# One layer of a vision transformer on one core: order of the first shift transfers, place of the turnings, queue of the token tiles

## The chip, the cores and the metric

The kernel runs on one core of one Trainium2 chip. Its time is the device time of one execution in microseconds (us). TensorE (PE) multiplies matrices, VectorE (DVE) and ScalarE (ACT) work on elements, GpSimd (POOL) helps, and SyncE (SP) mostly issues transfers. Each engine runs its own instructions in order and waits on semaphores for the others; a transfer is issued from an engine's queue and carried out by 16 DMA engines.

## What is computed

Four images of 224 x 224 pixels become 4 x 3136 tokens of 192 values, and these go through attention and a feed-forward part.

```python
def reference(x, L0_tok_W, ..., L0_ffn_alpha_a2):
    h = tokens(x)                          # patches of 4x4x4 pixels times W, plus bias and position
    h = h + attention(layernorm(h))
    h = h + ffn(layernorm(h))
    return h

    # attention, 12 heads of 16, per image
    scores = jnp.einsum('bhid,bhjd->bhij', q, k) / jnp.sqrt(HEAD_DIM)
    scores = scores + _chebyshev_bias(alphas, s, dtype)[None]
    probs = jax.nn.softmax(scores, axis=-1)
    ctx = jnp.einsum('bhij,bhjd->bhid', probs, v)

    # feed-forward, 192 -> 768 -> 192, with weights and activations rounded to -8..7
    x1 = jnp.einsum('bsd,hd->bsh', _quant_act(x0, alpha_a1), _quant_w(w1, alpha_w1))
    x1 = jnp.clip(jax.nn.gelu(x1 * alpha_w1 * alpha_a1.mean() + b1, approximate=False), -10.0, 10.0)
    x2 = jnp.einsum('bsh,dh->bsd', _quant_act(x1, alpha_a2), _quant_w(w2, alpha_w2))
    x2 = x2 * alpha_w2 * alpha_a2.mean() + b2
```

## The kernel before

It has three phases, one after the other, in three blocks of their own.

**Token phase** (`token_phase`). The 12544 tokens are cut into 28 units of 448. For a unit u: `front` multiplies the patches `pat_sb` into `tok_ps`; VectorE adds the position rows `pe_sb` (`tokens`), normalises, and TensorE turns the result (`turn`); three products with the query and key weights follow into `qk_ps` (L400, L402), and the values into `v_ps` (L370, L372). ScalarE casts each `qk_ps` into a high bf16 part (L575), VectorE takes the remainder (L504), ScalarE casts that (L571), GpSimd takes the rest (L630). ScalarE ends its part of a unit by copying `v_ps` (L615). From unit 10 on, 308 tiles of scores of the first group are computed between these products, and VectorE takes their maxima (L513). TensorE's and VectorE's code for unit u makes the tokens of unit u + 1.

Inputs of a unit are `pat_sb` (112 KB) and `pe_sb` (336 KB), in two buffers each. SyncE issues them (L252, L253) two units ahead, in front of the stores of a unit: `h_scratch`, three times `qk_scratch` (each waits for GpSimd), `v_scratch` (waits for ScalarE's copy). In the same queue stand, behind the stores of some units, loads for attention: the bias rows of `Z` and `B` behind unit 5, product rows of `Z` and `B` behind units 7 to 9, rows of `A` and `B` behind units 12 to 23.

**Attention phase** (`attention_phase`). 12 groups n, each of one image and four heads (`GROUP`). A group has 175 steps (`STEPS`): 7 query tiles `it` of 448, and for each 25 chunks k of 128 keys. In a step TensorE computes the transposed scores of four heads (`st_ps`, L828), ScalarE exponentiates them (L923), and TensorE multiplies the step before's with `V` into `o_ps` (L837, eight records a step). Softmax needs a maximum for each query row in advance: so each step also computes four tiles of scores of the next group (`s_ps`, L818, a ring of three banks, `SB`), and VectorE takes each tile's maximum (L941), 700 tiles for a group. They run 336 tiles (`LEAD`) ahead of the group's own start.

The maxima are used in three portions of query rows (`PORTIONS`: chunks 0 to 10, 11 to 17, 18 to 24). When a portion's last tile has been read, VectorE computes its shift (`shifts`: L957, L961, L964, L966). It must be turned from a column into rows: TensorE does this into a bank of the same ring (`turn`, L845), VectorE copies it to `shift_rows` (`turned_rows`, L972), and SyncE carries it by eight transfers into rows of `A` (`shift_load`, L779), which the scores contract over. `turns` is a list of places, in tiles of the group: the turning stands at the head of the step of that place, and `PER_STEP` (4) is the number of tiles in a step. TensorE waits for a portion's rows (`shift_in`) at query tile 0, 3 or 5.

For the very first portion the maxima come from the token phase. TensorE computes 28 leading tiles first (`first`), turning after four of them. SyncE, at the phase's start, issues 24 transfers for the third buffers (`load_bias_keys`, `load_bias`) and two into `V[1]` (`load_values`), and then `shift_load(0, 0, 0)`.

**Feed-forward phase** (`ffn_phase`): context and h are read back, normalised, quantised and multiplied.

Of the kernel before, what the change touches and what calls it, by code (L numbers as in the profile page):

```python
# [18 lines left out]
PATCH_LEN = CHANNELS * PATCH * PATCH  # L19
# [6 lines left out]
TILE = 448  # L26
TILES = TOKENS // TILE
UNITS = BATCH * TILES
# [119 lines left out]
def token_phase(nc, pat, wt, pe, wqk, wv, bias_r, alphas, key_rows, h_d, qk_d, v_d, g_d, kb_d, A, B, V0, row_max, neg_const, ident_b):  # L148
# [7 lines left out]
    with ExitStack() as ctx:  # L156
# [89 lines left out]
        def _(sp):  # L246
            def load(u):
                p = u % 2
                if u >= 2:
                    sp.wait_ge(tok_ready, u - 1)  # L250
                    sp.wait_ge(h_done, u - 1)
                sp.dma_start(pat_sb[0:PATCH_LEN, p, :], pat["x"][:, u * TILE:(u + 1) * TILE]).then_inc(tile_in[p], 16)  # L252
                sp.dma_start(pe_sb[:, p, :, :], pe_rows[u % TILES]).then_inc(tile_in[p], 16)  # L253

# [26 lines left out]
            sp.dma_start(kb_f, key_rows).then_inc(bias_in, 16)  # L281

            for u in range(UNITS):
                if u + 2 < UNITS:
                    load(u + 2)
                store(u)
                if u == 3:
                    sp.wait_ge(kb_cast, 1)
# [274 lines left out]
        def _(act):  # L563
# [21 lines left out]
            def turned(u):  # L585
# [3 lines left out]
                nc.scalar.copy(xt[:, p, 0, :], xt_ps[:, 0, 0:TILE]).then_inc(xt_copied, 1)  # L589
                nc.scalar.copy(xt[0:K1, p, 1, :], xt_ps[0:K1, 1, 0:TILE]).then_inc(xt_copied, 1)  # L590

            def body(u):
                p, more = u % 2, u + 1 < UNITS
                if u >= 2:
                    act.wait_ge(*stored(qk_out, u - 2, QK_TILES))
                    act.wait_ge(*stored(v_out, u - 2, 1))
                if u == 0:
                    act.wait_ge(bias_in, 32)
                    nc.scalar.copy(kb_b, kb_f).then_inc(kb_cast, 1)
                for t in bias_tiles(u):  # L600
                    bias_hi(t)
                split_hi(u, 0)
                if more:
                    front(u + 1)
                split_hi(u, 1)
                split_mid(u, 0)
                split_hi(u, 2)
                split_mid(u, 1)
                for t in bias_tiles(u):
                    bias_mid(t)  # L610
                split_mid(u, 2)
                if more:
                    turned(u + 1)
                act.wait_ge(v_ready, u + 1)
                nc.scalar.copy(v_sb[:, p, :, :, 0:HEAD_DIM].rearrange("q (a b) h w -> q a (b h) w", a=2),  # L615
                               v_ps[0:SUB, :, 0:2 * HIDDEN].rearrange("q a (c w) -> q a c w", w=HEAD_DIM)).then_inc(v_copied, 1)
# [21 lines left out]
def attention_phase(nc, qk_d, v_d, g_d, kb_d, ctx_d, A01, B01, V0, row_max0, neg_const, ident):  # L638
# [11 lines left out]
    LEAD = FIRST + ROUND  # L650


    turns = sorted([(hi * ROUND - LEAD + MAXES * (hi * ROUND <= LEAD) + PER_STEP, int(hi * ROUND <= LEAD), p)
                    for p, (_, hi) in enumerate(PORTIONS)])
    assert [e for _, e, _ in turns] == [0] * (len(PORTIONS) - 1) + [1]
    PLACES = MAXES + len(turns)
# [17 lines left out]
    with ExitStack() as ctx:  # L674
# [78 lines left out]
        def _(sp):  # L753
# [10 lines left out]
                        load_queries(sp, A[g], qk_d, g, s, n, bass.ds(b * TILES, TILES), qk_in[g])  # L764
                        load_keys(sp, B[g], qk_d, g, s, n, bass.ds(b * TILES, TILES), qk_in[g])

            load_bias_keys(sp, B[2], kb_d, range(SETS), bias_in)
            load_bias(sp, A[2], g_d, 2, range(SETS), bias_in)
            load_values(sp, V[1], v_d, 1, 0, v_in[1])

            def shift_load(n, g, p):
                hold(sp, passed, rows_done, index(n, p) + 1)
                lo, hi = PORTIONS[p]
# [24 lines left out]
                            shift_load(n + later, (g + later) % GROUPS, p)  # L798
                    store(b, g, n, it)

            groups(sp, lambda: shift_load(0, 0, 0), body)
            sp.wait_ge(ctx_out, 16 * GROUPS * BATCH * TILES + 16)

        @block.tensor
# [126 lines left out]
        def _(dve):  # L931
# [50 lines left out]
            def body(b, g, n, left):  # L982
                done, limit = 0, MAXES if left else MAXES - LEAD
                for at, later, p in turns:
                    if left or not later:
                        x = at + len([y for y, *_ in turns if y < at])
                        tiles(b, g, n, range(done, min(at - PER_STEP, limit)))
                        shifts((g + later) % GROUPS, n + later, p)
                        tiles(b, g, n, range(min(at - PER_STEP, limit), min(at, limit)))
                        turned_rows(bank(g, x), n + later, p)  # L990
                        done = at
                tiles(b, g, n, range(done, limit))
# [555 lines left out]
```

## Time and profile before

| | us |
|---|---|
| three runs: median, lowest, highest | 5459.32, 5450.77, 5468.80 |
| the profiled execution: time, span | 5467.3, 5465.4 |
| token phase, about | 0 to 485 |
| attention phase, about | 486 to 5108 |
| feed-forward phase, about | 5110 to 5465 |

The page lists busy time by engine and the costliest groups of instructions; the views of the trace list single instructions in order of time, the idle time before them and what ended it. A row's time is that of one execution under the profiler. Busy shares are means over the three phases, whose limits differ. TensorE's granted clock is given as a share of 2.4 GHz; 0.5 is 1.2 GHz.

### The profile page before, as it was taken

Reading aid. Unit: us, or ns where it says so; the run is one execution under the profiler, and the core shown is the slowest. Engines: PE = TensorE matmul, PEld = TensorE weight load, DVE = VectorE, ACT = ScalarE, POOL = GpSimd, SP = SyncE. Lnnn points to the kernel's source line nnn. Section 1 sums busy time; section 2 is a strip of 40 time slices with the busy share of each in tenths; the row PEclk is TensorE's granted clock in tenths of the full one; section 3 lists DMA queues with packets and bytes.
Section 4 is the critical chain, followed back from the end, with each engine's and each line's share of the span. In section 5 each row is a group of like instructions: output and inputs, shape, how many; then the busy total and the mean of one; then the engine's idle time right before and its main releaser. Section 6 shows DMA issues by size and latency. Waiting matters only on the chain. (4 is left out here: it accounts for less than half of the span.)

```text
span 5465.4 us, 110097 instructions
## 1 busy us (share of the span) xinstructions
PE 5202.0 (95%) x44960; PEld 2137.4 (39%) x44960; DVE 5005.0 (92%) x9733; ACT 4033.4 (74%) x4877; POOL 202.1 (4%) x157
## 2 busy tenths in 40 slices
PE   8787999999999999999999999999999999999667
PEld 5453333333333333333333333333333333332345
DVE  4698999999999999999999999999999999992388
ACT  3233777777787777777777777877877777778469
POOL 2111000000000000000000000000000000000222
PEclk8998999999999999999999999999999999999778
DMA  5576003003003003011030030030030000000531
GB/s 153 166 188 129 15 7 46 7 5 48 5 6 47 6 5 48 5 25 28 7 46 6 5 48 5 6 46 7 5 48 5 7 5 6 5 7 5 152 101 49
DMA packets 196836, 206.25 MB, mean 38 GB/s; under 512 B 59375, under 2 KB 174706, under 8 KB 196270
## 3 DMA queue, kind: packets, MB, share of 16 engines
q1 hardware_dynamic: 192754, 189.67, 16.6%
q10 hardware_dynamic: 3584, 9.64, 0.6%
q8 instruction: 350, 5.73, 0.5%
q14 instruction: 148, 1.21, 0.1%
HBM read 119.39 MB, written 79.23 MB: 36 GB/s over the span
## 5 line engine op out<-in xcount | busy, mean ns | idle before, releaser
L941 DVE TENSOR_REDUCE tile_max<-s_ps 128x1 f32<-128x512 f32 (+1 forms) x8092 | 4344.3, 613 | 76.3 <-PE s_ps L818 69.6
L923 ACT ACTIVATE P<-st_ps 128x896 f32<-128x896 f32 x4200 | 3623.6, 914 | 948.7 <-PE st_ps L828 946.5
L828 PE MATMUL st_ps<-A,B 64*128 64x448 bf16 x16800 | 2114.3, 349 | 6.7 <-ACT P L923 0.2
L837 PE MATMUL o_ps<-P,V 128*17 128x448 f32 x16800 | 1986.9, 545 | 4.8 <-ACT P L923 4.8
L818 PE MATMUL s_ps<-B,A 63*128 63x512 bf16 (+1 forms) x8092 | 1727.0, 356 | 52.9 <-DVE tile_max L941 32.5
L818 PEld LDWEIGHTS s_ps<-B,A 63*128 63x128 bf16 x8092 | 573.2, 93 | 1751.3 <-DVE tile_max L941 1506.4
L828 PEld LDWEIGHTS st_ps<-A,B 64*128 64x128 bf16 x16800 | 1021.5, 94 | 470.4 <-ACT P L923 172.6
L837 PEld LDWEIGHTS o_ps<-P,V 128*17 128x17 f32 x16800 | 278.0, 95 | 665.7 <-issue 649.4
L1283 POOL TENSOR_TENSOR h<-h,att 112x768 f32 (+1 forms) x28 | 50.6, 1808 | 4699.1 <-DVE att L1196 4680.5
L513 DVE TENSOR_REDUCE tile_max<-s_ps 128x1 f32<-128x448 f32 x308 | 174.7, 616 | 43.4 <-PE s_ps L381 43.4
L1192 DVE RECIPROCAL rec<-c_ps 112x48 f32<-112x48 f32 x28 | 12.7, 454 | 195.9 <-PE c_ps L1135 193.0
L575 ACT CAST parts<-qk_ps 128x448 bf16<-128x448 f32 x84 | 44.4, 529 | 175.0 <-PE qk_ps L402 174.9
L1325 PE MATMUL f_ps<-xqt,w1t 96*128 96x448 bf16 x336 | 89.9, 388 | 41.8 <-ACT act_sb L1417 37.3
L1135 PE MATMUL c_ps<-ident_f,cx 128*112 128x128 f32 x336 | 67.0, 381 | 58.4 <-DMA cx<-ctx_scratch 58.3
L381 PE MATMUL s_ps<-B,Z 128*128 128x448 bf16 x308 | 97.3, 366 | 19.7 <-DVE tile_max L513 19.1
L400 PE MATMUL qk_ps<-xt,wqk_sb 128*128 128x448 f32 x168 | 91.8, 631 | 24.9 <-DVE rest L504 24.8
L1417 ACT ACTIVATE act_sb<-f_ps,b,s 128x448 f32<-128x448 f32 x168 | 107.6, 749 | 0.2
L630 POOL TENSOR_TENSOR parts<-rest,parts 128x448 bf16<-128x448 f32 x84 | 87.1, 1040 | 379.6 <-ACT parts L571 379.5
L1245 ACT COPY moments<-mv 112x8 f32 (+1 forms) x28 | 5.5, 197 | 120.0 <-DVE mv L1209 120.0
L402 PE MATMUL qk_ps<-xt,wqk_sb 65*128 65x448 f32 x168 | 88.8, 613 | 0.0
L1135 PEld LDWEIGHTS c_ps<-ident_f,cx 128*112 128x112 f32 x336 | 59.0, 191 | 66.9 <-issue 37.0
L1426 ACT ACTIVATE act_sb<-act_sb,magic,inv_a 128x1344 f32<-128x1344 f32 x56 | 82.3, 1533 | 0.0
(122 smaller groups left out, 1512.9 us busy)
## 6 DMA issues: line engine op xcount, KB each, us to landing
qk_scratch<-parts SPq DMA_DIRECT2D x84, 336.0 KB, 2.2
B<-qk_scratch SPq DMA_DIRECT2D x288, 98.0 KB, 8.7
A<-qk_scratch SPq DMA_DIRECT2D x288, 98.0 KB, 7.8
ctx_scratch<-ctx_sb SPq DMA_DIRECT2D x84, 224.0 KB, 1.9
cx<-ctx_scratch SPq DMA_DIRECT2D x28, 672.0 KB, 5.5
v_scratch<-v_sb SPq DMA_DIRECT2D x28, 357.0 KB, 3.6
V<-v_scratch SPq DMA_DIRECT2D x12, 816.0 KB, 14.2
pe_sb<-in_pe SPq DMA_DIRECT2D x28, 336.0 KB, 4.7
```

What stands on the lines that cost most here:

```text
L381: nc.tensor.matmul(s_ps[:, t % 2, 0:TILE], Z[:, r, e, k * CHUNK:(k + 1) * CHUNK], B[0][:, r, 0, m * TILE:(m + 1) * TILE], start=True, stop ...
L400: nc.tensor.matmul(qk_ps[:, bank, 0:TILE], wqk_sb[:, 0, m * 128:(m + 1) * 128], xt[:, p, 0, :], start=True, stop=False)
L402: nc.tensor.matmul(qk_ps[:, bank, 0:TILE], wqk_sb[0:K1 + 1, 1, m * 128:(m + 1) * 128], xt[0:K1 + 1, p, 1, :], start=False, stop=True).then ...
L513: nc.vector.reduce_max(tile_max[:, t:t + 1], s_ps[:, t % 2, 0:TILE], axis=AX.X).then_inc(s_read, 1)
L818: nc.tensor.matmul(s_ps[:, bk, 0:width], A[g][at, r, 0, k * CHUNK:(k + 1) * CHUNK], B[g][at, r, 0, first:first + width], start=True, stop= ...
L828: return nc.tensor.matmul(st_ps[:, r, e, 0:TILE], B[g][at, r, s, k * CHUNK:(k + 1) * CHUNK], A[g][at, r, s, it * TILE:(it + 1) * TILE], st ...
L837: mm = nc.tensor.matmul(o_ps[32 * h:32 * h + VW, 0:TILE], V[g][:, k, h, :], P[:, (g + step) % PB, h // 2, h % 2, :], start=(k == 0), stop= ...
L923: nc.scalar.activation(P[:, (g + step) % PB, r, :, :], st_ps[:, r, :, 0:TILE], ACT.Exp).then_inc(p_done, 1)
L941: nc.vector.reduce_max(tile_max[p][:, e, r, k - PORTIONS[p][0], m:m + 1], s_ps[:, bk, 0:width], axis=AX.X).then_inc(s_read, 1)
L1135: mm = nc.tensor.transpose(c_ps[0:SUB, p, s, g * 128:(g + 1) * 128], cx[:, p, g, s * SUB:(s + 1) * SUB], ident[:])
L1325: mm = nc.tensor.matmul(f_ps[:, m % FB, 0:TILE], w1t[:, c, m * 128:(m + 1) * 128], xqt[:, c, :], start=(c == 0), stop=(c == 1))
L1417: nc.scalar.activation(act_sb[:, u % 2, m, :], f_ps[:, m % FB, 0:TILE], ACT.Gelu, bias=b1[:, m:m + 1], scale=s1[:, m:m + 1]).then_inc(S["g ...
```

## The change

Three edits, none of which alters what is computed.

1. In attention, SyncE issues the first portion's eight shift transfers before the 26 transfers for third buffers and `V[1]`.
2. A turning stands eight tiles behind the portion's last tile, not four; the shift itself stays where it was. So the places are 176, 372 and 680 instead of 172, 368 and 676.
3. From unit 2 on, the token phase's `pat_sb` and `pe_sb` are issued from ScalarE's queue, at the head of its unit u for unit u + 2, with the same two waits.

```diff
@@ token phase, sync
             def load(u):
                 p = u % 2
-                if u >= 2:
-                    sp.wait_ge(tok_ready, u - 1)
-                    sp.wait_ge(h_done, u - 1)
                 sp.dma_start(pat_sb[0:PATCH_LEN, p, :], pat["x"][:, u * TILE:(u + 1) * TILE]).then_inc(tile_in[p], 16)
                 sp.dma_start(pe_sb[:, p, :, :], pe_rows[u % TILES]).then_inc(tile_in[p], 16)
...
             for u in range(UNITS):
-                if u + 2 < UNITS:
-                    load(u + 2)
                 store(u)
@@ token phase, scalar
+            def load(u):
+
+                p = u % 2
+                act.wait_ge(tok_ready, u - 1)
+                act.dma_start(pat_sb[0:PATCH_LEN, p, :], pat["x"][:, u * TILE:(u + 1) * TILE]).then_inc(tile_in[p], 16)
+                act.wait_ge(h_done, u - 1)
+                act.dma_start(pe_sb[:, p, :, :], pe_rows[u % TILES]).then_inc(tile_in[p], 16)
+
             def body(u):
                 p, more = u % 2, u + 1 < UNITS
+                if u + 2 < UNITS:
+                    load(u + 2)
@@ attention phase
-    turns = sorted([(hi * ROUND - LEAD + MAXES * (hi * ROUND <= LEAD) + PER_STEP, int(hi * ROUND <= LEAD), p)
+    BEHIND = 2 * PER_STEP
+    turns = sorted([(hi * ROUND - LEAD + MAXES * (hi * ROUND <= LEAD) + BEHIND, int(hi * ROUND <= LEAD), p)
                     for p, (_, hi) in enumerate(PORTIONS)])
@@ attention phase, sync
-            load_bias_keys(sp, B[2], kb_d, range(SETS), bias_in)
-            load_bias(sp, A[2], g_d, 2, range(SETS), bias_in)
-            load_values(sp, V[1], v_d, 1, 0, v_in[1])
...
-            groups(sp, lambda: shift_load(0, 0, 0), body)
+            def first():
+                shift_load(0, 0, 0)
+                load_bias_keys(sp, B[2], kb_d, range(SETS), bias_in)
+                load_bias(sp, A[2], g_d, 2, range(SETS), bias_in)
+                load_values(sp, V[1], v_d, 1, 0, v_in[1])
+
+            groups(sp, first, body)
@@ attention phase, vector
-                        tiles(b, g, n, range(done, min(at - PER_STEP, limit)))
+                        tiles(b, g, n, range(done, min(at - BEHIND, limit)))
                         shifts((g + later) % GROUPS, n + later, p)
-                        tiles(b, g, n, range(min(at - PER_STEP, limit), min(at, limit)))
+                        tiles(b, g, n, range(min(at - BEHIND, limit), min(at, limit)))
                         turned_rows(bank(g, x), n + later, p)
```

**The start of attention on SyncE's queue.** Names are destination<-source. Before:

```order
L263 DMA v_scratch<-v_sb 112x4x204
L156 UNCONDITIONAL_BRANCH
L752 UNCONDITIONAL_BRANCH
L108 DMA B<-kb_scratch 16x3136 x8
L86 DMA A<-g_scratch 5x2x3136 x6
L100 DMA A<-g_scratch 1x2x3136 x2
L86 DMA A<-g_scratch 4x2x3136 x6
L100 DMA A<-g_scratch 2x2x3136 x2
L142 DMA V<-v_scratch 128x24x68
L144 DMA V<-v_scratch 64x68
L779 DMA A<-shift_rows 1x11x128 x8
L122 DMA A<-qk_scratch 16x7x448 x4
```

and now:

```order
L260 DMA v_scratch<-v_sb 112x4x204
L156 UNCONDITIONAL_BRANCH
L758 UNCONDITIONAL_BRANCH
L781 DMA A<-shift_rows 1x11x128 x8
L108 DMA B<-kb_scratch 16x3136 x8
L86 DMA A<-g_scratch 5x2x3136 x6
L100 DMA A<-g_scratch 1x2x3136 x2
L86 DMA A<-g_scratch 4x2x3136 x6
L100 DMA A<-g_scratch 2x2x3136 x2
L142 DMA V<-v_scratch 128x24x68
L144 DMA V<-v_scratch 64x68
L122 DMA A<-qk_scratch 16x7x448 x4
```

The eight shift transfers moved from behind the 26 others to the front of them; the group's loads (L122) follow in both.

**A turning on VectorE** (the first one inside a group; `tile_max` reads are counted together). Before:

```order
L941 TENSOR_REDUCE tile_max<-s_ps 128x1 x192
L957 TENSOR_REDUCE row_max<-tile_max 128x28
L961 TENSOR_TENSOR neg<-neg_const,row_max 128x28
L964 CAST shift<-neg 128x28
L966 TENSOR_TENSOR shift<-neg,shift 128x28
L941 TENSOR_REDUCE tile_max<-s_ps 128x1 x4
L972 COPY shift_rows<-s_ps 28x256
L941 TENSOR_REDUCE tile_max<-s_ps 128x1 x192
```

and now (the lines of the phase stand 8 further down):

```order
L949 TENSOR_REDUCE tile_max<-s_ps 128x1 x192
L965 TENSOR_REDUCE row_max<-tile_max 128x28
L969 TENSOR_TENSOR neg<-neg_const,row_max 128x28
L972 CAST shift<-neg 128x28
L974 TENSOR_TENSOR shift<-neg,shift 128x28
L949 TENSOR_REDUCE tile_max<-s_ps 128x1 x8
L980 COPY shift_rows<-s_ps 28x256
L949 TENSOR_REDUCE tile_max<-s_ps 128x1 x188
```

The four instructions of the shift stand where they stood, behind 192 reads; the copy of the turned rows stands behind eight more reads instead of four.

**The same turning on TensorE**, from the step before the old place. Before:

```order
L818 MATMUL s_ps<-B,A 128x288
L818 MATMUL s_ps<-B,A 128x512
L828 MATMUL st_ps<-A,B 128x448 x8
L818 MATMUL s_ps<-B,A 128x512 x2
L837 MATMUL o_ps<-P,V 17x448 x4
L845 MATMUL s_ps<-ident_b,shift 100x128 x2
L818 MATMUL s_ps<-B,A 128x288
L818 MATMUL s_ps<-B,A 128x512
L828 MATMUL st_ps<-A,B 128x448 x8
L818 MATMUL s_ps<-B,A 128x512 x2
L837 MATMUL o_ps<-P,V 17x448 x4
```

and now:

```order
L826 MATMUL s_ps<-B,A 128x288
L826 MATMUL s_ps<-B,A 128x512
L836 MATMUL st_ps<-A,B 128x448 x8
L826 MATMUL s_ps<-B,A 128x512 x2
L845 MATMUL o_ps<-P,V 17x448 x4
L826 MATMUL s_ps<-B,A 128x288
L826 MATMUL s_ps<-B,A 128x512
L836 MATMUL st_ps<-A,B 128x448 x8
L826 MATMUL s_ps<-B,A 128x512 x2
L845 MATMUL o_ps<-P,V 17x448 x4
L853 MATMUL s_ps<-ident_b,shift 100x128 x2
L826 MATMUL s_ps<-B,A 128x288
```

The turning (two transposes of `shift`) moved behind one more full step.

**Unit 6 of the token phase**, SyncE's queue from the loads behind unit 5's stores on. Before:

```order
L263 DMA v_scratch<-v_sb 112x4x204
L86 DMA Z<-g_scratch 5x2x3136 x6
L108 DMA B<-kb_scratch 16x3136 x4
L252 DMA pat_sb<-in_x 64x448
L253 DMA pe_sb<-in_pe 112x768
L258 DMA h_scratch<-h_sb 112x768
```

and now, with ScalarE's queue from unit 5's V copy on below it:

```order
L260 DMA v_scratch<-v_sb 112x4x204
L86 DMA Z<-g_scratch 5x2x3136 x6
L108 DMA B<-kb_scratch 16x3136 x4
L255 DMA h_scratch<-h_sb 112x768
L258 DMA qk_scratch<-parts 128x1344 x3
```

```order
L620 COPY v_sb<-v_ps 112x48x16
L591 DMA pat_sb<-in_x 64x448
L593 DMA pe_sb<-in_pe 112x768
L570 CAST parts<-qk_ps 128x448
L562 ACTIVATE sd<-ve 112x4
L570 CAST parts<-qk_ps 128x448
```

The two loads for unit 8 left SyncE's queue, where ten loads of `Z` and `B` stood ahead of them, and stand on ScalarE's behind a V copy and ahead of a cast of `qk_ps`.

## Rows read from the trace of the kernel before

**Rows 1.** The page: engine, busy us (share of the span), instructions.

```profile
PE 5202.0 (95%) x44960; PEld 2137.4 (39%) x44960; DVE 5005.0 (92%) x9733; ACT 4033.4 (74%) x4877; POOL 202.1 (4%) x157
```

**Rows 2.** Stretches: length; busy PE, PEld, DVE, ACT, POOL; clock, DMA share, GB/s.

```profile
501.60:515.00 13.40, 0.06 (x1) 0.00 (x1) 1.02 (x2) 0.00 (x0) 0.00 (x0) 0.50 0.26 44
520.00:600.00 80.00, 80.00 (x748) 30.77 (x740) 79.22 (x149) 64.28 (x77) 0.00 (x0) 1.00 0.52 66
```

**Rows 3.** Timeline, start of attention: start, us, engine, line, [idle before, what ended it].

```profile
489.34 0.27 DVE L972 COPY shift_rows<-s_ps 44x256 bf16<-44x256 bf16 x1
...
496.37 11.08 SPq L144 DMA_DIRECT2D V<-v_scratch  x1
...
500.69 0.97 PE L818 MATMUL s_ps<-B,A 63*128 63x512 bf16 x2 [0.18 <-DVE tile_max L941]
...
507.57 6.30 SPq L779 DMA_DIRECT2D A<-shift_rows  x8
...
515.00 0.61 PE L818 MATMUL s_ps<-B,A 63*128 63x288 bf16 x2 [13.34 <-DMA A<-shift_rows]
```

**Rows 4.** Timeline, SyncE and TensorE at the end of the first group.

```profile
887.08 6.64 SPq L779 DMA_DIRECT2D A<-shift_rows  x8
...
901.16 0.39 PE L818 MATMUL s_ps<-B,A 63*128 63x288 bf16 x2
```

**Rows 5.** Timeline, TensorE and VectorE around the first turning of a group.

```profile
601.76 0.95 PE L837 MATMUL o_ps<-P,V 128*17 128x448 f32 x8
...
603.94 0.95 PE L837 MATMUL o_ps<-P,V 128*17 128x448 f32 x8
...
606.02 0.95 PE L837 MATMUL o_ps<-P,V 128*17 128x448 f32 x8
...
607.45 0.36 DVE L957 TENSOR_REDUCE row_max<-tile_max 128x28 f32<-128x196 f32 x1
...
608.38 2.25 DVE L941 TENSOR_REDUCE tile_max<-s_ps 128x1 f32<-128x288 f32 x4
...
608.89 0.39 PE L818 MATMUL s_ps<-B,A 63*128 63x512 bf16 x1 [0.72 <-DVE tile_max L941]
609.20 0.95 PE L837 MATMUL o_ps<-P,V 128*17 128x448 f32 x8
610.08 0.31 PE L845 MATMUL s_ps<-ident_b,shift 128*100 128x128 bf16 x2
...
611.97 0.94 PE L837 MATMUL o_ps<-P,V 128*17 128x448 f32 x8
```

**Rows 6.** Waits (us, times, longest), and the longest in the timeline.

```profile
PE tok_xt_ps L335 <- DMA pe_sb<-in_pe: 10.2, 4, 5.7
...
131.17 0.66 PE L335 MATMUL tok_xt_ps<-wt_sb,pat_sb 65*112 65x192 f32 x1 [5.69 <-DMA pe_sb<-in_pe]
```

**Rows 7.** Timeline of SyncE's queue, the load for unit 8.

```profile
121.79 0.48 SPq L252 DMA_DIRECT2D pat_sb<-in_x  x1
122.31 0.58 SPq L253 DMA_DIRECT2D pe_sb<-in_pe  x1
```

**Rows 8.** Timeline of ScalarE around its start of unit 6.

```profile
115.63 0.80 ACT L615 COPY v_sb<-v_ps 112x768 f32<-112x768 f32 x1 [0.35 <-PE v_ps L372]
118.57 0.53 ACT L575 CAST parts<-qk_ps 128x448 bf16<-128x448 f32 x1 [2.14 <-PE qk_ps L402]
```

**Rows 9.** Instructions of line 253: durations in ns, min/median/max.

```profile
L253 SPq DMA_DIRECT2D pe_sb<-in_pe x28: 567/584/2507, 1.4 to 436.2; - x28
```

**Rows 10.** Stretches of the token phase, columns as in rows 2.

```profile
125.40:131.20 5.80, 0.11 (x2) 0.03 (x1) 0.00 (x0) 0.80 (x1) 0.19 (x1) 0.85 0.99 303
131.20:148.00 16.80, 16.80 (x44) 11.38 (x45) 5.85 (x18) 4.15 (x9) 3.06 (x3) 0.54 0.39 142
148.00:158.90 10.90, 9.71 (x47) 6.77 (x45) 6.30 (x18) 5.92 (x11) 3.19 (x3) 1.00 0.86 186
```

## The prediction

> **What bounds the kernel now.** The profiled execution took 5467.3 us, its span is 5465.4 us, and the three runs shown have a median of 5459.32 us. The profiled one is 8 us over that median: its sum is made against 5467.3, and what it saves is then taken off 5459.3.
>
> I began with the page's busy times [rows 1]: TensorE 95%, VectorE 92%. That is an average over three phases, so the stretches come next [rows 2]. In an undisturbed stretch of attention TensorE is busy 80.00 us of 80 and VectorE 79.22: TensorE sets the pace, VectorE is 1% short of it. Only what gives TensorE back time counts there. The exception is the start of attention: from 501.6 to 515.0 us TensorE is busy 0.06 us and VectorE 1.02. In the token phase neither engine is full, so there the waits of TensorE are read one at a time, and which input ended each.
>
> **Part 1, first shift rows ahead of the other loads.** In the timeline of that hole [rows 3] the shift rows are in SBUF at 489.34 + 0.27 = 489.6 us. TensorE ends its 28 leading tile scores at 500.69 + 0.97 = 501.66. But SyncE is still issuing, last a transfer into V that holds its queue for 11.08 us, so the eight row transfers begin at 507.57, take 6.30 to issue, and TensorE goes on at 515.00, 1.1 us after the last issue ended. That wait is the row's 13.34 us.
>
> After the change SyncE waits for the rows at once and issues them from 489.7 on. With the 6.30 us of this row, or the 6.64 us of a later set [rows 4], plus 1.1 to land, they are in at 497.5, 4 us before TensorE has finished its leading tiles. The wait then goes whole. Next late is VectorE: it still reads leading tiles (its 1.02 us in the hole), so TensorE's second body tile waits for a bank, some 0.4 us. I take 13.3 - 0.4 = **12.9 us**, between 11 and 14: the clock stands at 0.50, the 1.2 GHz level, all through the hole and the leading tiles, and TensorE's busy stretch after it starts at that level too, as it does now, with a stretch of it that may differ by a few us.
>
> What is moved back: 26 issues for the key rows, bias rows and V of later groups. They begin at about 496 instead of 486 and end at 517 to 518; the loads behind them move from 514 to 518. The first one that anybody reads is needed when the next group begins, at 901.16 [rows 4], some 380 us later, so they are hidden. SyncE's new wait at 486 holds only these.
>
> **Part 2, turning eight tiles behind.** The order rows show what moves: on VectorE the four instructions of the shift stay right behind the portion's last tile, the copy of the turned rows comes 8 reads later instead of 4, and TensorE's turning comes one step later. There are 35 turnings in the body. The timeline of one [rows 5]: from one `o_ps` group to the next is a step; an ordinary one takes 603.94 - 601.76 = 2.18 us, the two with a turning 611.97 - 606.02 = 5.95, 1.6 us more than two ordinary ones. Of this TensorE idles 0.72 at the fourth tile, since VectorE works on the shift from 607.45 to 608.38 before it frees a bank. This chain doesn't move, so this part stays. Of the second step, 611.97 - 609.20 = 2.77 us, 0.59 are beyond an ordinary one: the turning itself (0.31), and a wait in the ring of three banks, of which the turning takes one.
>
> Does an ordinary step between let VectorE catch up? An ordinary step costs TensorE 2.18 us, and VectorE does 1% less work than that, so it gains 0.02 us on TensorE in it. The turning then meets the ring in the same state. I take **0**. Bounds: it gains at most what the second step has beyond the turning's own 0.31 us, 0.28 x 35 = 10 us; it loses at most as much again if the ring comes out worse.
>
> It also gives the next group's first rows one step less. Now the eight issues end at 887.08 + 6.64 = 893.7 and land about 1.1 later; TensorE begins the group at 901.16 [rows 4], 6.3 us later. One step (2.2) off leaves 4.1 us. Covered, eleven times; without that cover each us late costs 11 us.
>
> **Part 3, token tiles on ScalarE's queue.** It takes 26 pairs of issues off SyncE and puts them at the head of ScalarE's unit, behind the copy of V of the unit before. Both semaphores that ScalarE waits for there have been passed: they tell of a unit's tokens, which TensorE and VectorE made before the V that ScalarE has just copied. TensorE waits for late token tiles 4 times, 10.2 us in all, at most 5.7 [rows 6]. The longest is at 131.17. SyncE issued that load at 121.79 to 122.89 [rows 7], behind six Z and four B loads; ScalarE was done with its V copy at 116.43 [rows 8]. So the load is issued 5.4 us sooner, and with the 8.3 us that this one took from its issue's end to TensorE (131.17 - 122.89) it is in at 125.8, against 131.17 - 5.69 = 125.5 when TensorE wanted it: 5.4 of 5.7 us go. The other three make 4.5 us together and go with the same head start. Direct gain **10 us**, between 4.5 (below) and 10.2.
>
> The price on ScalarE: a pair takes 0.48 + 0.58 = 1.06 us [rows 7]; ScalarE is idle for 2.14 us between V copy and next cast there [rows 8]. Hidden, 26 times. The slowest of these issues on SyncE was 2.51 us [rows 9]; one such would cost about 1 us. Behind the pair on ScalarE stand the casts of `qk_ps`, for which VectorE's `rest` waits; if the cover were gone it would be 26 x 1.06 = 28 us.
>
> The clock comes on top. TensorE's granted clock was 0.85 in this idle stretch and 0.54, mostly the 1.2 GHz level, in the next 16.8 us, while the unit after it ran at 1.00 in 10.9 us [rows 10]. The idle 5.8 us came just before the fall. With it gone that unit may stay at 2.4 GHz and take some 11 us: 6 us more. But the clock falls in this phase at places without a long wait too, and the DMA engines are at a share of 0.99 in 125.4 to 131.2 and 0.86 after, so transfers that TensorE waits for two units later may eat some of it. I take **4 us**, between 0 and 7.
>
> **Sum**: 12.9 + 0 + 10 + 4 = 27 us: 5467.3 becomes 5440, and the median 5459.3 becomes **5432 us**, 0.49% less. I count 0.3%, 16 us, as what a measurement of this kernel can tell from no change.
>
> The Trainium skill, in DMA: Bandwidth & Descriptors, "Issuing engines are not separate DMA queues", speaks against part 3: transfers from any engine run on the same 16 DMA engines and interleave, so another issuer saves only the issuing sequencer's time. By it a late tile is not late for want of a queue. The trace agrees at one place of four, the share of 0.99 [rows 10]; its result is the second rival.
>
> **Rivals.**
> 1. Full gain as above: 5432, chance 0.55.
> 2. The transfers, not the issue, are late: where the DMA engines are full (0.99 at 303 GB/s [rows 10]) the tile lands at 131 all the same, and the clock falls as now. Only the three short waits go, 4.5 us: 5459.3 - 12.9 - 4.5 = 5442. For it: the share. Against: the load would no longer stand behind ten others in one queue. Chance 0.15.
> 3. Part 1 alone pays: ScalarE's issues, or clock falls elsewhere, eat what part 3 brings: 5459.3 - 12.9 = 5446. Chance 0.12.
> 4. The turnings gain after all, because a step later VectorE has really caught up: 5432 - 10 = 5422. Against: 79.22 of 80. Chance 0.12.
> 5. Slower: the first rows of a group land late. From 4.1 us of delay on, each further us of landing costs 11 us; 8 us more than now in each of the eleven, 11 x (8 - 4.1) = 43 us, would give 5432 + 43 = 5475. Only small transfers are under way there, and the issue times (6.64) differ little from the 6.30 of the first set. Chance 0.03.
> 6. The shift rows aren't what TensorE waits for at 515, but something else that lands then; part 1 does nothing: 5445. The release is named by the row itself. Chance 0.03.
>
> **Range and chances.** 5414 to 5449 holds the first four and the sixth, and the terms' bounds; rivals and scatter beyond it are left out with under 0.2. Faster by over 0.3%: the first and fourth, most of the second at its edge: 0.78. Within: 0.18. Slower: 0.04.
>
> **What would show it.** Part 1: SyncE's shift transfers start near 490, TensorE's wait there is under 1 us, the first exponentials come near 503.5 less what the token phase saved. Part 2: steps of a turning still 3.2 and 2.8 us in sum, VectorE's order changed only; no wait for shift rows at a group's start. Part 3: no wait of TensorE for `pe_sb` over 1 us, ScalarE's idle time before its first cast of a unit shorter by 1.1 us, the granted clock at 1.00 in the unit after 125 us. I am wrong if the step of a turning shrinks by over 0.1 us, if loads still land late with the DMA engines full, or if ScalarE's issues delay the casts.

## The result, and the profile after

| | median us | lowest to highest | runs |
|---|---|---|---|
| before | 5460.15 | 5441.95 to 5471.87 | 20 |
| after | 5441.06 | 5431.56 to 5448.41 | 20 |

The ratio is 0.9966 with an interval of [0.9960, 0.9972]: 19.1 us less, 0.34%. The prediction said 5432, 27 us less. The profiled execution after took 5439.1 us, 28.2 less than the profiled one before, and that is more than the change gives: in the feed-forward phase, whose code the change leaves alone, the profile after is 8.7 us shorter (347.3 to 338.7 us). What follows goes by the stretches ahead of that phase.

Busy times hardly moved [rows 1]. The page of the kernel after:

```profile
PE 5182.3 (95%) x44960; PEld 2123.3 (39%) x44960; DVE 5005.2 (92%) x9733; ACT 4032.2 (74%) x4877; POOL 201.9 (4%) x157
```

**Start of attention.** The timeline of the kernel after, the rows that answer to [rows 3]: start, us, engine, line, instruction, idle time before it and what ended it.

```profile
479.22 2.24 DVE L949 TENSOR_REDUCE tile_max<-s_ps 128x1 f32<-128x288 f32 x4
...
481.38 0.27 DVE L980 COPY shift_rows<-s_ps 44x256 bf16<-44x256 bf16 x1
...
481.75 6.40 SPq L781 DMA_DIRECT2D A<-shift_rows  x8
...
494.12 0.60 PE L826 MATMUL s_ps<-B,A 63*128 63x512 bf16 x1 [0.18 <-DVE tile_max L949]
494.13 1.72 PE L836 MATMUL st_ps<-A,B 64*128 64x448 bf16 x7
...
495.57 1.73 ACT L931 ACTIVATE P<-st_ps 128x896 f32<-128x896 f32 x2 [16.21 <-PE st_ps L836]
...
498.66 11.27 SPq L144 DMA_DIRECT2D V<-v_scratch  x1
```

The rows are issued 0.1 us after VectorE has copied them, their issues end at 488.15, and TensorE goes from the leading tiles to the body at 494.12 without waiting for them: the 13.34 us are gone. From VectorE's first leading read to ScalarE's first exponential it is 495.57 - 479.22 = 16.35 us; before it was 29.28 (487.18 to 516.46). That is 12.93 us, and the working had 12.9. The transfer that holds SyncE for 11 us is still there (498.66), now with nobody behind it who waits.

**A turning.** The timeline of TensorE around the first one, the rows that answer to [rows 5]:

```profile
586.53 0.95 PE L845 MATMUL o_ps<-P,V 128*17 128x448 f32 x8
...
589.39 0.39 PE L826 MATMUL s_ps<-B,A 63*128 63x512 bf16 x1 [0.72 <-DVE tile_max L949]
589.71 0.95 PE L845 MATMUL o_ps<-P,V 128*17 128x448 f32 x8
...
591.88 0.95 PE L845 MATMUL o_ps<-P,V 128*17 128x448 f32 x8
592.76 0.31 PE L853 MATMUL s_ps<-ident_b,shift 128*100 128x128 bf16 x2
...
594.63 0.57 PE L845 MATMUL o_ps<-P,V 128*17 128x448 f32 x4
```

The steps are 589.71 - 586.53 = 3.18, then an ordinary one of 2.17, then 594.63 - 591.88 = 2.75. Before, the two were 3.18 and 2.77. The stall of 0.72 while VectorE works on the shift stands as it was, and the step of the turning is 0.02 us shorter. From the start of the first exponential to the end of the last one, the whole attention phase is 4590.5 us against 4590.1.

**Token phase.** The waits for a transfer in the first 500 us, VectorE's and then TensorE's (us in total, times, longest):

```profile
DVE h_sb L465 <- DMA h_scratch<-h_sb: 14.2, 3, 8.4
...
PE tok_xt_ps L330 <- DMA B<-qk_scratch: 10.8, 1, 10.8
```

and VectorE's before:

```profile
DVE h_sb L470 <- DMA h_scratch<-h_sb: 5.1, 1, 5.1
```

No wait for `pe_sb` is left of the four with 10.2 us [rows 6]. But VectorE now waits 14.2 us, three times, for an earlier store of `h` to leave the buffer that it is to write; before it did so once, 5.1 us. Waits for token tiles and for `h` together were 15.3 us and are 14.2. The longest stands where the longest late tile had been, in the timeline of VectorE:

```profile
123.91 0.96 DVE L465 TENSOR_TENSOR h_sb<-tok_xt_ps,pe_sb 112x768 f32<-112x768 f32 x1 [8.39 <-DMA h_scratch<-h_sb]
```

SyncE's queue just before shows why:

```profile
108.56 0.33 SPq L260 DMA_DIRECT2D v_scratch<-v_sb  x1
109.00 3.35 SPq L86 DMA_DIRECT2D Z<-g_scratch  x6
112.39 1.70 SPq L108 DMA_DIRECT2D B<-kb_scratch  x4
114.14 0.42 SPq L255 DMA_DIRECT2D h_scratch<-h_sb  x1
```

The store stands behind the same ten loads for attention behind which the token tiles had stood [rows 7]. It is issued at 114.14 and has landed at 123.7, 9.6 us later. Before, the same store and the addition that needs its buffer were these, the third line telling how long the store took to land:

```profile
122.94 0.43 SPq L258 DMA_DIRECT2D h_scratch<-h_sb  x1
...
134.11 0.96 DVE L470 TENSOR_TENSOR h_sb<-tok_xt_ps,pe_sb 112x768 f32<-112x768 f32 x1 [10.69 <-PE tok_xt_ps L335]
...
DMA to landing us min/median/max: 9.1/9.1/9.1
```

It had landed at 132.0. But TensorE waited for `pe_sb` until 131.17, so that VectorE's addition came at 134.11: the late tile covered the late store, by 2.1 us. And the clock fell all the same. Stretches of the kernel after, columns as in [rows 2]; the first two answer to [rows 10]:

```profile
124.90:135.20 10.30, 7.96 (x23) 6.07 (x24) 5.45 (x17) 3.17 (x8) 3.06 (x3) 0.50 0.31 116
135.20:148.00 12.80, 12.43 (x61) 9.38 (x60) 6.61 (x19) 6.35 (x13) 3.19 (x3) 1.00 0.89 219
261.50:271.70 10.20, 9.06 (x23) 5.62 (x24) 8.00 (x21) 2.66 (x6) 3.10 (x3) 0.50 0.70 181
482.00:500.00 18.00, 16.36 (x51) 4.24 (x53) 16.52 (x32) 3.23 (x4) 0.00 (x0) 0.50 0.43 72
```

VectorE's wait of 8.39 us holds up TensorE for 5.30 us, until 127.24. In this idle time its clock falls, and it has the 1.2 GHz level for 10 us, and again for 10 us behind the wait of 2.18 us that ends at 258.79. The last row is for the start of attention, further down. Unit 8 takes 18.7 us from 117.42 to 136.12; the one before it took 9.9.

**ScalarE.** The token tiles' issues in the timeline, the rows that answer to [rows 8]:

```profile
107.73 0.80 ACT L620 COPY v_sb<-v_ps 112x768 f32<-112x768 f32 x1 [0.35 <-PE v_ps L367]
107.74 0.47 ACTq L591 DMA_DIRECT2D pat_sb<-in_x  x1
108.25 0.60 ACTq L593 DMA_DIRECT2D pe_sb<-in_pe  x1
110.67 0.53 ACT L570 CAST parts<-qk_ps 128x448 bf16<-128x448 f32 x1 [2.14 <-PE qk_ps L397]
```

The two issues end at 108.85 and the cast comes at 110.67, behind the same 2.14 us, in which issues don't count as work. They cost nothing there, and VectorE's waits for these casts (`rest`) did not grow: 23.4 us in all, 31.5 before.

### The profile page after: what moved, and what is told of

Same layout as the page of the kernel before. It is cut to its first block and busy times, and to the rows that moved or that the text cites. A ratio compares the mean times of both kernels' runs of the same rounds, so it can differ in the third digit from the quotient of the medians.

```text
span 5437.1 us, 110071 instructions
## 1 busy us (share of the span) xinstructions
PE 5182.3 (95%) x44960; PEld 2123.3 (39%) x44960; DVE 5005.2 (92%) x9733; ACT 4032.2 (74%) x4877; POOL 201.9 (4%) x157
## 5 line engine op out<-in xcount | busy, mean ns | idle before, releaser
L1333 PE MATMUL f_ps<-xqt,w1t 96*128 96x448 bf16 x336 | 88.4, 381 | 43.9 <-ACT act_sb L1425 38.8
L376 PE MATMUL s_ps<-B,Z 128*128 128x448 bf16 x308 | 99.3, 373 | 19.7 <-DVE tile_max L508 19.1
L1143 PE MATMUL c_ps<-ident_f,cx 128*112 128x128 f32 x336 | 54.3, 325 | 65.3 <-DMA cx<-ctx_scratch 63.9
L465 DVE TENSOR_TENSOR h_sb<-tok_xt_ps,pe_sb 112x768 f32<-112x768 f32 x28 | 26.6, 952 | 54.5 <-PE tok_xt_ps L330 40.3
```

Source lines behind the costliest of these rows:

```text
L376: nc.tensor.matmul(s_ps[:, t % 2, 0:TILE], Z[:, r, e, k * CHUNK:(k + 1) * CHUNK], B[0][:, r, 0, m * TILE:(m + 1) * TILE], start=True, stop ...
L1333: mm = nc.tensor.matmul(f_ps[:, m % FB, 0:TILE], w1t[:, c, m * 128:(m + 1) * 128], xqt[:, c, :], start=(c == 0), stop=(c == 1))
```

## The experiments

The kernel before ran with each on the same chip; its median was between 5460 and 5461 every time. "Less" and "more" are against it unless another kernel is named. Three theories were open for the missing 8 us: what part 3 lacks is a matter of order, SyncE has the `h` stores in the wrong place; or the 16 DMA engines are full there, and an order only passes the lateness on; or the parts disturb each other.

### The parts alone

Part 1 alone, in SyncE's code for attention:

```diff
-            load_bias_keys(...); load_bias(...); load_values(...)
...
-            groups(sp, lambda: shift_load(0, 0, 0), body)
+            def first():
+                shift_load(0, 0, 0)
+                load_bias_keys(...); load_bias(...); load_values(...)
+
+            groups(sp, first, body)
```

> Only the first shift transfers move ahead of the other loads; turnings and token loads as before. If the start of attention gives what I read from the two traces: from VectorE's first leading read to the first exponential 16.3 us instead of 29.3, less some 1 us for steps that now run at half clock, so 11.5 to 13 us less than before, ratio 0.9977 to 0.9979. If the change's gain were mostly in the token phase: under 6 us. TensorE's wait of 13 us for the shift rows gone, and the wait of 5.7 us for the token tile of unit 8 still there.

5446.4 (5442.15 to 5457.44, 8 runs), ratio 0.9976 [0.9965, 0.9986]: 13.1 us by the ratio, 13.7 by the medians. The step from leading read to exponential is 480.90 to 497.26 = 16.36 us. The 12.9 stand.

Part 2 alone:

```diff
+    BEHIND = 2 * PER_STEP
-    turns = sorted([(... + PER_STEP, int(hi * ROUND <= LEAD), p)
+    turns = sorted([(... + BEHIND, int(hi * ROUND <= LEAD), p)
...
-                        tiles(b, g, n, range(done, min(at - PER_STEP, limit)))
+                        tiles(b, g, n, range(done, min(at - BEHIND, limit)))
```

> Only the turnings move, to eight tiles behind. My theory: no effect, under 1 us of 5460 (the second step of a turning 2.75 instead of 2.77 us). Rival, VectorE has caught up a step later: up to 10 us less. Rival, the next group's rows land late: TensorE waits for shift rows at the groups' starts and the time rises.

5458.82 (5447.38 to 5476.14, 11 runs), 0.9996 [0.9986, 1.0007]: about 2 us less, and the interval includes no difference.

Part 3 alone:

```diff
@@ sync
-                if u + 2 < UNITS:
-                    load(u + 2)
...
@@ scalar, at the head of its unit
+                if u + 2 < UNITS:
+                    load(u + 2)
```

> Only the token tiles go to ScalarE's queue. With the change's whole gain at 19 us and part 1 at 12, some 7 us less than before. The trace should show no wait of TensorE for pe_sb, and instead VectorE waiting some 8 us for the store of unit 6's h before the tokens of unit 8, as in the changed kernel. If ScalarE's issues cost time: no gain or a loss.

5455.26 (5448.55 to 5469.99, 11 runs), 0.9992 [0.9983, 1.0001]: 4.8 us less where the working had 14, and the interval, from 0.5 us more to 9.3 less, leaves 14 out. No wait for `pe_sb` is left, and the wait for the `h` store is there with this part alone:

```profile
129.05 0.96 DVE L465 TENSOR_TENSOR h_sb<-tok_xt_ps,pe_sb 112x768 f32<-112x768 f32 x1 [8.94 <-DMA h_scratch<-h_sb]
```

The ratios give 13.1 + 2.2 + 4.4 = 19.7 us for the parts, against 18.6 for the whole (5460.15 x 0.0034). The parts add up, but each has an interval of 5 to 6 us either way, so this alone would not show that they don't disturb each other. That something is missing in part 3 is shown by its own run.

### Which cause the new wait has

The kernel after, with each unit's `h` store moved in front of the attention loads:

```diff
+            def store_h(u):
+                sp.wait_ge(h_done, u + 1)
+                sp.dma_start(h_rows[u], h_sb[:, u % 2, :, :]).then_inc(h_out[u % 2], 16)
...
-                sp.wait_ge(h_done, u + 1)
-                sp.dma_start(h_rows[u], h_sb[:, p, :, :]).then_inc(h_out[p], 16)
+                if u == 0:
+                    store_h(0)
...
                 sp.dma_start(v_rows[u], v_sb[...]).then_inc(v_out[c][p], 16)
+                if u + 1 < UNITS:
+                    store_h(u + 1)
```

> The changed kernel, with each unit's h store issued by SyncE before the loads that stand behind the previous unit's stores, instead of behind them. Theory A, the h store is late because it stands in the queue behind those loads: VectorE's waits for it (8.4, 3.6 and 2.2 us) and TensorE's 5.3 us go, the units at 117 and 253 us stop being slow, 8 to 15 us less than the changed kernel, 5426 to 5433. Theory B, the DMA engines are full there whatever the order: the store lands as late, no difference, 5441.

5434.98 (5430.31 to 5437.75, 5 runs), 0.9947 [0.9933, 0.9961]: 25 to 29 us less, what had been predicted for the change. Against the kernel after it is 6 us less by the medians, under the 8 to 15 expected. Of the three waits one is left, a unit later:

```profile
132.63 0.96 DVE L471 TENSOR_TENSOR h_sb<-tok_xt_ps,pe_sb 112x768 f32<-112x768 f32 x1 [4.90 <-DMA h_scratch<-h_sb]
```

Unit 8 takes 9.9 us (119.75 to 129.64) instead of 18.7, and the last copy of V, where the token phase ends, comes at 464.15 instead of 471.24.

Next, parts 1 and 2 with everything left on SyncE: behind a unit's V store stand the token tiles of unit u + 3, then the next `h` store, and only then the attention loads. ScalarE issues nothing.

```diff
-                if u + 2 < UNITS:
-                    load(u + 2)
+                if u == 0:
+                    load(2)
                 store(u)
...
+                if u + 3 < UNITS:
+                    load(u + 3)
+                if u + 1 < UNITS:
+                    store_h(u + 1)
```

> Parts 1 and 2, and instead of part 3 the order alone, all on SyncE: behind a unit's V store first the token tiles for three units on and the next unit's h store, then the loads for attention. Theory A, the place in SyncE's queue is what made both late: as good as the changed kernel with the h store ahead, 5435, 6 us under the changed kernel, and ScalarE's queue is not needed for it. Rival, it takes a second queue beside SyncE's: token tiles still late behind earlier stores and loads, TensorE's 5.7 us wait back, 5445 or more.

5429.6 (5424.9 to 5432.37, 5 runs), 0.9942 [0.9929, 0.9956]: 31 us less. SyncE's queue in its timeline, against the one of the kernel after above:

```profile
110.48 0.33 SPq L267 DMA_DIRECT2D v_scratch<-v_sb  x1
110.91 1.80 SPq L252 DMA_DIRECT2D pat_sb<-in_x  x1
112.76 0.58 SPq L253 DMA_DIRECT2D pe_sb<-in_pe  x1
113.38 0.43 SPq L257 DMA_DIRECT2D h_scratch<-h_sb  x1
113.92 2.78 SPq L86 DMA_DIRECT2D Z<-g_scratch  x6
116.74 1.71 SPq L108 DMA_DIRECT2D B<-kb_scratch  x4
```

VectorE waits for no `h` store any more; one wait for a tile is left:

```profile
131.45 1.55 PE L343 MATMUL tok_xt_ps<-wt_sb,pat_sb 65*112 65x192 f32 x8 [2.07 <-DMA pe_sb<-in_pe]
```

So it is the order: the second queue gives nothing that the right order in one queue doesn't give. Single executions of all the kernels here say the same. From ScalarE's copy of V for unit 4 to the one for unit 9, the five units around the late transfers take:

| token phase | us, one execution of each kernel |
|---|---|
| as before (the kernel before, parts 1 and 2 alone, and two kernels that come below) | 57.8 to 63.8 |
| part 3 (alone, and the kernel after) | 56.8, 58.3 |
| part 3 with the `h` store in front | 54.1 |
| all on SyncE in this order (this kernel, and two that come below) | 50.1, 50.8, 51.6 |

In the stretches of this kernel the clock stays at 1.00, with the DMA engines as full as they ever were there [rows 10]:

```profile
115.00:125.00 10.00, 9.64 (x45) 6.80 (x45) 6.41 (x20) 5.13 (x11) 3.21 (x4) 1.00 0.95 228
125.00:135.00 10.00, 7.93 (x41) 6.11 (x40) 4.25 (x9) 3.76 (x7) 3.17 (x3) 1.00 0.92 304
135.00:145.00 10.00, 9.64 (x46) 6.80 (x45) 6.41 (x19) 5.23 (x11) 3.19 (x3) 1.00 0.99 264
```

Shares of 0.92 to 0.99, and TensorE loses 2.07 us. The rule of the Trainium skill that the prediction named, in DMA: Bandwidth & Descriptors, "Issuing engines are not separate DMA queues", is borne out in its conclusion: another issuing engine brought no transfer forward that its place in the queue would not have.

Do full engines play no part, then? Some transfers stay slow in the right order. The `h` store behind the wait of 4.90 us above was issued at 121.15 and landed at 132.44, 11.3 us later, where the median of such stores is 5.0 in the kernel after. So the ten loads one unit earlier, behind unit 4, in both of these kernels:

```diff
-                if u == 5:
+                if u == 4:
```

> The changed kernel with the h store ahead, and the ten loads of Z and B behind unit 4 instead of unit 5, where TensorE is busy at the low clock and the DMA engines have a share of about a half. If DMA engines that are full around units 7 to 9 are what is left (VectorE's wait of 4.9 us for an h store at 132 us): that wait goes, 3 to 8 us less than 5435. If not: no difference.

> The kernel with the order alone on SyncE (5429.6), the ten loads of Z and B behind unit 4 instead of 5. In its profile TensorE still waits 2.07 us for the token tile of unit 9. If this is backlog of those ten loads: the wait goes and 0 to 4 us are gained, 5426 to 5430. If not, the same.

5433.25 (5431.68 to 5435.86, 5 runs) where it was 5434.98, and 5429.62 (5423.04 to 5440.32, 4 runs) where it was 5429.6: no difference clear of the scatter in either. In the first the 4.90 us for the store are gone, and the five units take 49.5 us instead of 54.1. But unit 10 behind them takes 31.9 us instead of 30.7, with this wait of TensorE in it, which was 11.7 us (10.78 in the kernel after, 10.00 before):

```profile
165.63 0.63 PE L336 MATMUL tok_xt_ps<-wt_sb,pat_sb 65*112 65x192 f32 x1 [12.79 <-DMA B<-qk_scratch]
```

TensorE waits there for the rows of the first scores, and their loads stand in SyncE's queue behind the stores of units 7, 8 and 9; in the kernel after the last of them is issued up to 162.67 and TensorE goes on at 166.96. A part of what was gained ahead of it, 1.2 of 4.6 us, is given back in this unit. In the second kernel the five units take 50.6 us instead of 51.6, and unit 10 takes 30.9 instead of 29.8. These are single executions, and the three with all on SyncE and the ten loads in their old place have 11.6, 12.0 and 12.9 us for this wait, so where the rest goes isn't shown. It is the longest wait of TensorE for a transfer in the token phase of every kernel here, and the change doesn't touch it.

### How near the turned rows are to being late

Parts 1 and 2 with the turning twenty tiles behind instead of eight, three steps more:

```diff
-    BEHIND = 2 * PER_STEP
+    BEHIND = 5 * PER_STEP
```

> Parts 1 and 2 with the turnings twenty tiles behind instead of eight, to price the cover of the next group's first rows. The eight issues now end 4.6 us before they are needed, less 1.1 for landing counted already; three steps later (6.5 us) they are 1.9 us late at each of 11 groups: 15 to 21 us over 5446, so 5461 to 5467, with a wait of TensorE for shift rows at each group's start. If the cover were larger than I count: 5446 and no wait. If VectorE caught up with more steps between: less than 5446.

5485.64 (5481.74 to 5492.57, 4 runs), 1.0041 [1.0025, 1.0056]: 39 us more than part 1 alone. The waits of TensorE in attention name the rows, eleven times, once a group:

```profile
PE s_ps L821 <- DMA A<-shift_rows: 22.1, 11, 3.1
```

The prediction's slack of 4.1 us at eight tiles says that three more steps of 2.18 make the rows 2.4 us late; the waits are 1.9 us in ten groups and 3.1 in one. The slack was right to 0.5 us. The price was not: 22 us of waits cost 37 us of attention (4627.4 us, against 4590.1 with part 1 alone). The timeline of TensorE and the stretches around the first of them:

```profile
889.89 0.95 PE L840 MATMUL o_ps<-P,V 128*17 128x448 f32 x8 [0.41 <-ACT P L926]
892.74 0.39 PE L821 MATMUL s_ps<-B,A 63*128 63x288 bf16 x2 [1.90 <-DMA A<-shift_rows]
```

```profile
892.70:894.80 2.10, 1.68 (x15) 0.97 (x15) 1.73 (x4) 1.20 (x2) 0.00 (x0) 0.89 0.83 240
894.80:898.00 3.20, 3.20 (x19) 1.07 (x19) 2.54 (x5) 2.26 (x3) 0.00 (x0) 0.54 1.17 153
898.00:905.00 7.00, 7.00 (x70) 2.82 (x64) 6.57 (x13) 4.89 (x6) 0.00 (x0) 1.00 1.18 149
```

Behind the wait the clock is at 0.54 for over 3 us in which TensorE gets through 19 matmuls, and then 70 in 7 us. It fell like this at 8 of the 11 group starts and at none in the kernel after. The eleven groups tell the two costs apart. Where the clock stayed up, three times, a group is 1.8 us longer than the 384.6 to 384.9 us it has with part 1 alone, which is its wait. Where the clock was at 0.50 for 3.4 us (five times) it is 3.0 to 3.4 us longer, for 6.8 us (twice) 4.5, and for 10.2 us, in the group with the wait of 3.1, 6.7.

### What in part 1 is the 13 us

The kernel before, with the two transfers into `V[1]` alone moved behind the shift rows; the 24 others stay ahead.

```diff
-            load_values(sp, V[1], v_d, 1, 0, v_in[1])
...
+            def first():
+                shift_load(0, 0, 0)
+                load_values(sp, V[1], v_d, 1, 0, v_in[1])
```

> The kernel before with only the two transfers into V[1] behind the first shift transfers, the 24 key and bias transfers still ahead. If the V transfer's 11 us of queue time is most of the hole: TensorE's wait falls from 13.3 us to 1.7 to 2.5. If the hole is the 24 others or the landing: it stays over 5 us.

One run, 5445.88, so the time can't tell much; the trace can. The row of the wait, from the timeline:

```profile
498.89 0.61 PE L820 MATMUL s_ps<-B,A 63*128 63x288 bf16 x2 [4.76 <-DMA A<-shift_rows]
```

The wait is 4.8 us, more than the 1.7 to 2.5 expected and under the 5 of the other theory. The eight issues begin at 488.40 and end at 494.69, and TensorE goes on 4.2 us later, where before it went on 1.1 us after the last issue; why the rows landed slower here isn't shown. So moving the two `V` transfers, the partial one above all, buys 8.6 of the 13.34 us, two thirds. How much of the rest is the 24 others and how much is landing stays open.

### A stall that the change leaves

The 0.72 us at every shift is VectorE's. The kernel with all on SyncE, with three of the four instructions of a shift given to GpSimd, which is idle in attention, from the second portion on:

```diff
                     dve.wait_ge(max_done, k + 1)
+                    return
...
+            def shifts(g, n, p):         # GpSimd
+                pool.wait_ge(max_done, k + 1)
+                pool.wait_ge(turned, k)
+                nc.gpsimd.tensor_tensor(neg[...], neg_const[p][...], row_max[p][...], ALU.subtract)
+                nc.gpsimd.tensor_copy(shift[:, 0, 0:count], neg[:, 0:count])
+                nc.gpsimd.tensor_tensor(shift[:, 1, 0:count], neg[...], shift[:, 0, ...], ALU.subtract)
```

> The kernel with the order alone on SyncE (5429.6), and three of the four shift instructions (neg, its bf16 part, the remainder) on GpSimd from the second portion on, the maximum over the portion staying on VectorE. If TensorE's 0.72 us at a turning is VectorE's 0.93 us of shift work ahead of the bank: 0.57 us of it goes, the first step of a turning 2.6 instead of 3.2 us, 35 x 0.57 = 20 us less, 5410. If GpSimd's chain is too slow for the turning a step later, or holds up VectorE: no gain or a loss.

5414.67 (5405.86 to 5420.46, 4 runs), 0.9919 [0.9901, 0.9936]: 46 us less than before, 15 less than with all on VectorE; 5410 was expected. Its timeline:

```profile
572.99 0.95 PE L848 MATMUL o_ps<-P,V 128*17 128x448 f32 x8
...
574.49 0.36 DVE L969 TENSOR_REDUCE row_max<-tile_max 128x28 f32<-128x196 f32 x1
...
574.93 0.24 POOL L1021 TENSOR_TENSOR neg<-neg_const,row_max 128x28 f32<-128x28 f32 x1 [109.28 <-DVE row_max L969]
575.23 0.21 POOL L1024 CAST shift<-neg 128x28 bf16<-128x28 f32 x1
575.52 0.24 POOL L1026 TENSOR_TENSOR shift<-neg,shift 128x28 bf16<-128x28 f32 x1
575.58 0.95 PE L848 MATMUL o_ps<-P,V 128*17 128x448 f32 x8
```

The step with the shift is 575.58 - 572.99 = 2.59 us, 0.59 less, and 35 x 0.59 = 20.6; attention is 4570.0 us, 19.8 less than with all on VectorE (4589.8). Here the turning eight tiles behind might have had a use, so the same with four:

```diff
-    BEHIND = 2 * PER_STEP
```

> As the kernel with the shift on GpSimd, but with the turning four tiles behind as before the change. If part 2's room of one more step matters once the shift takes a longer way over GpSimd: TensorE waits at the turning for the shift and this is 5 to 30 us slower than its neighbour with eight. If GpSimd is done within the four reads (2.2 us): the same time.

5416.81 (5414.11 to 5419.34, 4 runs), 0.9917 [0.9901, 0.9934], attention 4570.3 us: the same. The place of the turning is worth nothing with either.

## Why the prediction came out as it did

The predicted 5432 is 9 us below the median, inside the range and on the predicted side: "faster by over 0.3%" with 0.34%, barely. Part 1 alone brings 13 of the 19 us, so the side and the range, which is 35 us wide, came right although one of three parts did not; that it was enough for 0.3% is luck.

**Part 1, the wait goes whole, 12.9 us.** Right: 12.93 in the traces, 13 alone. Its signs came: transfers right behind the copy, no wait, the first exponential sooner. How long the body then runs at the 1.2 GHz level differs from one execution to the next and isn't the change's doing. In the kernel after it is some 6 us (to 500.4) and before some 3.5, so that the fortieth exponential comes 43.9 us behind the first instead of 42.5; but it is 42.3 with part 1 alone and 43.8 with part 2 alone, which still has the long wait.

**Part 2, nothing, since VectorE gains 0.02 us in an ordinary step.** Right, with the size too: steps of 3.18 and 2.75, 2.2 us by the ratio alone within an interval of some 6 either way, and no effect again beside the last experiment.

**Part 3, "5.4 of 5.7 us go", "direct gain 10 us", "I take 4 us" for the clock.** This is the step that failed. The waits for `pe_sb` went, all four, as worked out: the load for unit 8 had landed at 112.8. The working had 125.8, which is 117.9 here, as this execution is 7.9 us ahead of the one before at that place (V copy at 107.73 instead of 115.63): issued ahead of the ten loads, it took 4.0 us from its issue's end and not 8.3. What did not follow is that the time goes with them. The working asked who waits for the tiles, and not what else stands behind the same ten loads. The `h` store does (L255), VectorE waits for it at the same addition that reads the tile, and it cost 8.4 us at the place of the 5.7. The trace of before had it: with the tile in time the addition would have come 5.7 us sooner, at 128.4, and the store landed at 132.0. None of the six rivals names it. Then "with it gone that unit may stay at 2.4 GHz" failed too, since the new wait brought the same fall. Part 3 measured 4.8 us where 14 had been taken. With the store moved as well (the fourth experiment) the time is 5435, and with the order alone 5430: the 27 us were there to be had, by one more edit than the change makes.

**Rival 2, full DMA engines.** Its time, 5442, is the one measured, but its mechanism is not: the tiles did not land late. The experiment with all on SyncE has shares of 0.92 to 0.99 and no wait for a tile over 2.07 us. That its time came is chance: it adds up part 1 and 4.5 us for the short waits. For what is left, stores that still take up to 11.3 us to land, it stays open.

**Rival 3, part 1 alone pays,** is near in time (5446) but not in its causes: ScalarE's issues did not cost anything (2.14 us idle as before, the pair inside), and what ate part 3's gain was the `h` store, with the fall of the clock at the same place and not elsewhere.

**Rival 5, "each further us costs 11 us".** The slack of 4.1 us was right to 0.5 us. The price was not: beside the 22.1 us waited, 15 more were lost, and they fall on the eight groups in which the clock fell, so some 2 us of lateness cost 37 and not 22.

**Signs.** Three came otherwise. The idle row of ScalarE was to be 1.1 us shorter and stays 2.14, since that view does not count issues. The clock was to be 1.00 after 125 us and was 0.50. And the first exponential was to come near 503.5 less the 10.0 us by which the last V copy of the token phase was earlier (481.20 to 471.24), 493.5, and came at 495.57: the step from that copy to VectorE's first leading read was 8.0 us instead of 6.0. It is 6.0 with part 1 alone, so this too isn't the change's.

That the ordered place of a transfer counts for more than its queue is shown. That the clock at 1.2 GHz follows from the wait there rests on the traces of all thirteen kernels: in the seven in which TensorE stands idle at that place for 4.67 to 5.85 us, for the late tile or behind VectorE's wait for the store, it falls in this time and is low for 6.8 to 17.1 us. A shorter idle time goes either way: 1.81 us with the `h` store in front, and the clock is low for 6.8 us; 2.07 us with all on SyncE, and it stays up, as it does in the four with less. Why it is low for 6.8 us once and 17.1 another time is not settled. What the token phase takes also scatters: the five kernels that leave its code as before end it between 473.5 and 482.8 us.

## What to carry to other kernels

Before a late transfer is moved, list everything that stands behind the same cause in its queue, and who waits for each: the longest wait covers the others, and the next one takes its place. Put transfers in one queue in the order in which they are needed before you open a second queue. Here, with two engines full to 1%, moving a step's place gave nothing, while moving 0.6 us of its work from VectorE to the idle GpSimd gave 0.59 us each time.

## What was not expected of the hardware

- One partial transfer (64 x 68 pieces of `V`, L144) held the queue that issues it for 11.08 us before and 11.27 after, while most others hold it for 0.3 to 0.8 us. This is not a fixed price: of its twelve in the kernel before the shortest is 3.4 us, the median 11.3 and the longest 13.2, and issued right behind the shift rows it was 3.88 us. Most of the largest single gain, 8.6 of 13.3 us, comes from standing in front of it.
- A wait of 1.9 us, with 0.41 us of idle time two us ahead of it, was followed in seven of ten groups by a fall of the granted clock to 0.50 after attention had run at 1.00 for hundreds of us, and in three by none.
- A store of 336 KB behind ten loads took 9.6 us to land from its issue, where the median of such stores is 5.0 us in that kernel.
